# Block attention with routing: the expert choice one step of the pipeline sooner

## The chip, the core and the metric

The kernel runs on one core of a Trainium2 chip. The core has a matrix engine (TensorE, PE in the profile), a vector engine (VectorE, DVE), an activation engine (ScalarE, ACT), a general engine (GpSimd, POOL) and a queue engine (SyncE, SP) that issues transfers. Each engine works through its own list of instructions in order, and semaphores tie the lists together. The metric is the device time of one execution in microseconds (us).

## What is computed

The program is a network of eleven stages over 4096 tokens of width 128. The change touches the second stage, in which an attention layer over blocks of 64 tokens and the routing of the mixture of experts behind it are worked through together. In the reference, `src` is normed tokens for the attention, and the layer's output is added to the running `x`; the mixture then takes the normed new `x`:

```python
# attention inside blocks of 64 tokens, 8 heads of 16
scores = jnp.einsum('bnqhd,bnkhd->bhnqk', q, k) * dk ** (-0.5)
probs = jax.nn.softmax(scores, axis=-1)
out = jnp.einsum('bhnqk,bnkhd->bnqhd', probs, v).reshape(B, S, D)
return out @ Wo + bo
...
# mixture: 64 experts, 8 per token, at most 160 tokens for an expert
gates = jax.nn.softmax(logits, axis=-1)
w_topk, idx_topk = jax.lax.top_k(gates, TOPK)
w_topk = w_topk / denom
rank = jnp.arange(A) - starts[se]
valid = rank < CAPACITY
buf = jnp.zeros((NUM_EXPERTS, CAPACITY, H), x.dtype).at[se, rank].set(x[st], mode='drop')
...
x = x + _L0_attn_ref(_layernorm(x, axis=-1), ...)
x = x + 0.5 * _L0_ffn_ref(_layernorm(x, axis=-1), ...)
```

So each token gets 8 experts (the choice), 8 weights, a rank among the tokens of each chosen expert, and with it a slot in a table of rows. A token's row is written to each of its slots by scatters.

## The kernel before, in words

The stage is written by hand as a software pipeline. `BlockAttention.steps()` runs b from -5 to 21, and each engine has a loop over b in which its part of every running piece stands in a fixed order. A block n of attention is 256 tokens (16 blocks). In step b the scores of block b+2, the queries, keys and values of block b+4, the probabilities of block b and the output of block b-1 are worked on. The routing goes by groups of 512 tokens (8 groups, two blocks each); `group(b, first)` gives the group whose piece with offset `first` falls in step b, so that each piece comes every other step. Before the change the pieces of group g are:

- step 2g+2, DVE: the root for the norm (`dve_root`, L152 to L187); step 2g+3: the normed rows (`dve_rows`, L2132), their transposition on PE into the bank `front` (`pe_front`, L2236) and its copy `xT` on ACT (L2223);
- step 2g+4: the logits on PE (`pe_logits`, L2247), on DVE the centring of the logits (`dve_centre`, L2141 and L2142), the exponential on ACT (L2227), and the gates on DVE (`dve_gates`, L2146 to L2148);
- step 2g+5, DVE: the choice (`dve_choose`, L2153 to L2165) and the weights (`dve_weights`, L2172 to L2176);
- step 2g+6: the ranks on PE (`pe_rank`, L2254 and L2256), the slots on DVE (`dve_slots`, L2182 to L2193), and the scatters on POOL (`pool_send`, L2074): 32 for each of the groups 0 to 2, then 10 and 4 for groups 3 and 4, and none for the last three unless slots are left. Each scatter writes one row for each of 128 tokens.

Even steps thus hold centring, gates and slots, odd steps the rows and the choice. The words used below for the other pieces on DVE, in the order of a step: maxima of the scores (`dve_maxima`, L2395), division (`dve_divide`, L2402 and L2406), values (`dve_values`, L2416), normed block (`dve_rows`, L2387), then at the end the finish (`dve_finish`, L2425, the output of block b-1 added to x), the statistics (`dve_stats`, L2118 and L2121) and, in even steps, the root. On PE the order is scores, queries and keys, turn (`pe_turn`, L2610), ranks, logits, probability strips (L2571), values, front, back (L2628), the block's transposition (L2560), the maxima's transposition, weighing (`pe_weigh`, L2650) and output (L2551). On POOL a step's residual (L2325, which waits for the normed block) stands ahead of the scatters. From step 16 on, each step also works on one group of the shared expert (`dve_gate` L1900, `dve_add` L1906, PE L1932 and L1942).

Of the kernel before, what the change touches and what calls it, by code (L numbers as in the profile page):

```python
# [19 lines left out]
GROUPS = TILES // TPG  # L20
# [12 lines left out]
class Phase:  # L33
# [5 lines left out]
    def __init__(self, nc, name):  # L39
        self.nc, self.name, self.ctx, self.sems = nc, name, ExitStack(), []  # L40
# [480 lines left out]
def lowrank_ffn(nc, c, name, w, cv=None):  # L521
# [4 lines left out]
    with Phase(nc, name) as ph:  # L526
# [105 lines left out]

        @block.tensor
        def _(pe):
            def times_u1(k):
                if k == 0:
# [181 lines left out]
class RoutingApart:  # L818
# [4 lines left out]

    E, K, CAP = 8, 2, 1280
    DEPTH, LATE = 4, 4
# [259 lines left out]
class FullAttention:  # L1085
# [47 lines left out]
    r = None  # L1133
# [862 lines left out]
class Routing(Shared):  # L1996
# [10 lines left out]
    KNOWN = SURE + len(FIRST)  # L2007
    PER = 16 * TPG * K

    def __init__(self, ph, c, m, front, logits, hidden, out, later, kept):  # L2010
        E = self.E
        self.m = m
        self.init_shared(ph, c, later, range(later.first), hidden, out)
        self.front, self.rank, self.logits = front[:, :], front[:, 0:TPG * E], logits[:, 0:TPG * E]
        self.wg = c.gate
        self.row = [ph.sb(f"row{i}", [P, TPG, m.R]) for i in range(self.DEPTH)]
        self.idx = [ph.sb(f"idx{i}", [P, TPG, self.K], U32) for i in range(self.DEPTH)]
        self.full = [ph.sb(f"full{i}", [P, 1], I32) for i in range(self.DEPTH)]
        self.least = ph.sb("leastf", [P, 1])
        self.over = [ph.sb(f"over{i}", [P, 1]) for i in range(len(self.FIRST))]  # L2020
        self.line = [ph.sb(f"line{i}", [1, P]) for i in range(len(self.FIRST))]
        self.most = ph.sb("most", [1, 1])
        self.base = ph.sb("base", [P, E])
        self.lg, self.gates, self.left, self.valid, self.key = (
            ph.sb(n, [P, TPG, E]) for n in ("lg", "gates", "left", "valid", "key"))
        self.top, self.last = ph.sb("top", [P, TPG, 8]), ph.sb("last", [P, TPG, 8])
        self.mx, self.total = ph.sb("rmx", [P, TPG]), ph.sb("total", [P, TPG])
        self.mask = ph.sb("mask", [P, TPG, E], BF16)
        self.before = [ph.sb(f"before{i}", [P, TPG, E], BF16) for i in range(2)]
        self.xT = [ph.sb(f"xT{i}", [P, GT]) for i in range(kept)]  # L2030
        self.st, self.mv = ph.sb("rst", [P, 2, 6]), ph.sb("rmv", [P, TILES, 2])
        self.rsqrt = Rsqrt(ph, c, "rln", TPG)
        (self.shared_in, self.consts, self.stats, self.moments, self.rows_ready, self.fronted, self.xT_ready,
         self.l_done, self.l_ready, self.e_ready, self.steps, self.masked, self.before_ready, self.ranked, self.rank_read, self.idx_ready,
         self.least_ready, self.full_ready) = (
            ph.sem(s) for s in ("shared_in", "rconsts", "rstats", "rmoments", "rows_ready", "fronted", "xT_ready",
                                "l_done", "l_ready", "re_ready", "rsteps", "masked", "before_ready", "ranked", "rank_read", "idx_ready",
                                "least_ready", "full_ready"))
        self.sent = ph.sem("sent")
        self.early = [ph.sem(f"early{i}") for i in range(2)]  # L2040
        self.rest = [ph.sem(f"rest{i}") for i in range(len(self.FIRST))]
        self.over_ready, self.line_in = ph.sem("over_ready"), ph.sem("line_in")
        self.count = 0
# [186 lines left out]

    def pe_front(self, pe, n):
        pe.wait_ge(self.rows_ready, TPG * (n + 1))
        if n >= 2:
            pe.wait_ge(self.rank_read, n - 1)
        for t in range(TPG):
            ins = self.nc.tensor.transpose(self.front[:, t * P:(t + 1) * P], self.row[n % self.DEPTH][:, t, 0:D],  # L2236
                                           self.c.ident[:, :])
        ins.then_inc(self.fronted, 1)
# [11 lines left out]

    def pe_rank(self, pe, n):
        pe.wait_ge(self.before_ready, n + 1)
        pe.wait_ge(self.xT_ready, min(n + 2, GROUPS))
        self.nc.tensor.matmul(self.rank, self.c.ones_b[:, :], self.before[n % 2][:, :, :].rearrange("p t e -> p (t e)"),  # L2254
                              start=True, stop=False)
        self.nc.tensor.matmul(self.rank, self.c.below_b[:, :], self.mask[:, :, :].rearrange("p t e -> p (t e)"),  # L2256
                              start=False, stop=True).then_inc(self.ranked, 1)

class BlockAttention:
# [82 lines left out]
    def pool(self, g, others):  # L2342
        self.norms.pool(g, 0)
        self.pool_setup(g)
        self.norms.pool(g, 1)
        g.wait_ge(*others)
        for b in self.steps():
            for n in (range(2) if b == -5 else (b + 6,)):
                if self.real(n):
                    self.pool_residual(g, n)  # L2350
            if self.group(b, 6) is not None:
                self.r.pool_send(g, self.group(b, 6))

    def sp(self, sp):
        for b in range(-4, self.NB):
            n = b + 4
            if self.real(n):
                sp.wait_ge(self.qkT_ready, 2 * (n + 1))  # L2360
                if n == 0:
                    sp.wait_ge(self.first_made, 3)
                if n == 1:
                    sp.wait_ge(self.made, self.STRIPS_MADE)
                if n >= self.RING:
                    sp.wait_ge(self.e_done, n - self.RING + 1)
                for i in range(4):
                    sp.dma_start(self.qk[n % self.RING][32 * i:32 * i + 16, :, :, :].rearrange("p s x n -> p s (x n)"),
                                 self.qkT[n % 2][32 * i:32 * i + 32, :, :].rearrange("p x n -> p (x n)")
                                 ).then_inc(self.qk_in[n % 2], 16)  # L2370
                sp.dma_start(self.qk[n % self.RING][16:P:32, :, 0, :], self.none[:, :]).then_inc(self.qk_in[n % 2], 16)
            n = b + 2
            if self.real(n):
                sp.wait_ge(self.mt_ready, n + 1)
                sp.dma_start(self.qk[n % self.RING][16:P:32, :, 0, :], self.mxT[n % 2][:, :]
                             ).then_inc(self.mx_in[n % 2], 16)
            if self.group(b, 6) is not None:
                self.r.sp_over(sp, self.group(b, 6))

# [46 lines left out]
    def dve(self, v):  # L2428
        r = self.r
# [2 lines left out]
        self.norms.dve(v, 1)  # L2432
        r.dve_start(v)
        for b in self.steps():
            to_row, to_gate, to_choose, to_slot = (self.group(b, n) for n in (3, 4, 5, 6))
            if self.real(b + 2):
                self.dve_maxima(v, b + 2)
            if to_row is not None:
                r.dve_rows(v, to_row)
            if to_slot is not None:  # L2440
                r.dve_slots(v, to_slot)
            if self.group(b, 7) is not None:
                r.dve_full(v, self.group(b, 7))
            if to_gate is not None:
                r.dve_centre(v, to_gate)
            if self.real(b - 1):
# [185 lines left out]
    def pe_weigh(self, pe, n):  # L2632
# [7 lines left out]
            pe.wait_ge(self.r.xT_ready, self.group(n, 3) + 1)  # L2640
        if self.group(n, 4) is not None:
            pe.wait_ge(self.r.l_ready, self.group(n, 4) + 1)
        if self.group(n, 6) is not None:
            pe.wait_ge(self.r.rank_read, self.group(n, 6) + 1)
        for t in range(2):
            for s in range(2):
                for i in range(4):
                    for k in range(2):
                        rows, at = slice(B * k, B * k + B), (2 * t + s) * B
                        m = self.nc.tensor.matmul(  # L2650
                            self.acc[k][32 * i:32 * i + 32, at:at + B],
                            self.va[n % self.RING][rows, t, 4 * s + i, :], self.pT[n % 2][rows, i, at:at + B],
                            start=True, stop=True, tile_position=(B * k, 32 * i), skip_group_check=True)
# [9 lines left out]
    def pe(self, pe, weights, others):  # L2663
        r = self.r
        for b in self.steps():
# [7 lines left out]
                pe.wait_ge(*others)  # L2673
            if self.real(b - 1):
                self.pe_turn(pe, b - 1)
            if self.group(b, 6) is not None:
                r.pe_rank(pe, self.group(b, 6))
            if self.group(b, 4) is not None:
                r.pe_logits(pe, self.group(b, 4))
            if self.real(b):  # L2680
# [27 lines left out]
def block_attention(nc, c, name, w, m, mats, later):  # L2708


    with Phase(nc, name) as ph:
# [1 line left out]
        bq, bqs, bk = ph.sb("bq", [P, 1]), ph.sb("bqs", [P, 1]), ph.sb("bk", [P, 1])  # L2713
        bv, bo = ph.sb("bv", [P, 2, D]), ph.sb("bo", [P, D])
        at = BlockAttention(ph, c, wq, wk, wv, wo, bqs, bk, bv[:, :, :].rearrange("p t d -> p (t d)"), bo)
        at.r = Routing(ph, c, m, *at.acc, (at.strip[0:2], at.strip[2:4]), (at.fb, at.pb), later, later.first)
        weights, others, ready = ph.sem("weights"), ph.sem("others"), ph.sem("ready")
        OTHERS = 80
        block = ph.block(drained=False)
# [205 lines left out]
def routing_alone(nc, c, name, w, m, mats, kernel, parts, later):  # L2925
# [3 lines left out]
    with Phase(nc, name) as ph:  # L2929
        front, logits = ph.bank("front"), ph.bank("logits")  # L2930
        hidden = [[ph.bank(f"h{i}{j}") for j in range(2)] for i in range(2)]
        r = Routing(ph, c, m, front, logits, hidden, [ph.bank(f"o{i}") for i in range(2)], later, 3)
        c.kz_of[kernel] = nc.dram_tensor(f"{kernel}_kernel", (D, W_KZ), F32, kind="Internal").ap()
        sk = StateKernel(ph, w, c.kz_of[kernel], parts)
        late, c.x_late = c.x_late, False
# [1634 lines left out]
```

## Time and profile before

| what | value |
|---|---|
| three runs | 3459.86, 3448.16, 3460.14 us, median 3459.86 |
| profiled execution | 3459.46 us, of which the span of the core is 3457.8 us |
| busy over the span | PE 2585.4 us, DVE 2033.6, ACT 1367.2, POOL 1780.7 |
| the stage of the change | about 550 to 926 us of the span |

The span is the time from the first to the last instruction in the trace. Busy shares over the whole span say little here, since eleven stages with different limits are averaged; the stage itself has to be read from its own part of the timeline. In the views, "idle before" is the time that an engine stood still ahead of an instruction, and the name behind the arrow is what ended it; "issue" means that nothing in the trace explains the wait, "remote" that the event came from another engine while that engine's instruction had ended before.

### The profile page before, as it was taken

How to read it: one execution, taken by the hardware profiler on the slowest of the kernel's cores; microseconds unless marked ns; L12 is line 12 of the kernel's file. 1: busy time of each engine (PE TensorE's matmuls, PEld its weight loads, DVE VectorE, ACT ScalarE, POOL GpSimd, SP SyncE). 2: the span in 40 equal slices, each digit the busy share in tenths (PEclk: the TensorE clock that was granted, in tenths of full speed). 3: DMA queues.
4: the chain of work that ended last, by engine and by line, in shares of the span. 5: the costliest groups of instructions: out<-in, count | busy, mean ns of one | idle time of the engine just before them, and what ended most of it. 6: DMA issues, size and time to landing. Idle time of an engine off the chain costs nothing. (4 is left out here: it accounts for less than half of the span.)

```text
span 3457.8 us, 68536 instructions
## 1 busy us (share of the span) xinstructions
PE 2585.4 (75%) x24634; PEld 1696.7 (49%) x24634; DVE 2033.6 (59%) x5869; ACT 1367.2 (40%) x2937; POOL 1780.7 (51%) x2004
## 2 busy tenths in 40 slices
PE   2248895544899866899988999573788886999573
PEld 1127883333588634566655555363333332555262
DVE  4365435333533465568874788413899998788313
ACT  1112222111222132436653566333667662666333
POOL 5615772344077431249983123554788885123454
PEclk8669997665799978989998999786899998999796
DMA  9106873111199564401100111122212120111122
GB/s 377 62 1 168 211 186 85 52 59 32 44 228 226 124 200 133 171 19 18 20 10 13 19 26 30 45 83 71 105 49 98 49 98 13 23 23 31 52 80 90
DMA packets 220291, 296.21 MB, mean 86 GB/s; under 512 B 34144, under 2 KB 177023, under 8 KB 213728
## 3 DMA queue, kind: packets, MB, share of 16 engines
q1 hardware_dynamic: 175648, 252.99, 23.3%
q0 software_dynamic: 44352, 39.40, 6.0%
q8 instruction: 174, 2.85, 0.3%
q14 instruction: 117, 0.96, 0.1%
HBM read 183.97 MB, written 102.50 MB: 83 GB/s over the span
## 5 line engine op out<-in xcount | busy, mean ns | idle before, releaser
L3990 POOL TENSOR_TENSOR l3am_db<-l3am_du,l3am_bs 128x1024 f32<-128x1024 f32 x127 | 298.0, 2369 | 38.3 <-DVE l3am_hh L4228 34.5
L4228 DVE TENSOR_TENSOR_SCAN l3am_hh<-l3am_dA,l3am_db 128x1024 f32<-128x1024 f32 x128 | 291.7, 2280 | 0.9 <-ACT l3am_dA L4128 0.8
L1217 POOL TENSOR_TENSOR l2a_pT<-l2a_pT,kept 128x512 int32<-128x512 int32 x213 | 264.4, 1283 | 34.6 <-ACT l2a_pT L1423 34.6
L3243 POOL DMA_INDIRECT l0f_table<-l0f1e_y,l0f1e_idx x128 | 182.2, 1423 | 126.6 <-DVE l0f1e_y L3207 76.0
L3243 POOL DMA_INDIRECT l0f_table<-l0f2e_y,l0f2e_idx x128 | 178.9, 1398 | 124.3 <-DVE l0f2e_idx L3205 79.6
L4359 PE MATMUL l3am_y<-l3am_hc,ident 128*128 128x512 f32 x512 | 242.4, 596 | 0.0
L4128 ACT ACTIVATE l3am_dA<-l3am_dl,l3am_al 128x512 f32<-128x512 f32 x256 | 166.2, 682 | 130.4 <-DVE l3am_hh L4228 126.8
L1304 DVE CUSTOM_DVE_ANT_0 l2a_junk<-l2a_s,addend 128x256 f32<-128x256 f32 x486 | 176.6, 421 | 41.5 <-PE l2a_s L1540 33.0
L1297 DVE TENSOR_REDUCE l3f1a_mx<-l3f1a_s 128x2 f32<-128x512 f32 x243 | 156.4, 684 | 40.5 <-PE l3f1a_s L1540 32.3
L1297 DVE TENSOR_REDUCE l3f2a_mx<-l3f2a_s 128x2 f32<-128x512 f32 x243 | 156.3, 684 | 36.9 <-PE l3f2a_s L1540 32.0
L1423 ACT ACTIVATE l3f2a_pT<-l3f2a_e 128x512 f32<-128x512 f32 x241 | 132.7, 596 | 83.7 <-PE l3f2a_e L1563 81.3
L1423 ACT ACTIVATE l3f1a_pT<-l3f1a_e 128x512 f32<-128x512 f32 x241 | 132.9, 596 | 83.0 <-PE l3f1a_e L1563 81.1
L1563 PE MATMUL l2a_e<-l2a_qk 32*128 32x256 f32 x964 | 163.0, 411 | 1.0 <-DVE l2a_mx L1304 0.8
L1540 PE MATMUL l3f1a_s<-l3f1a_qk 32*128 32x256 f32 x972 | 160.3, 418 | 3.8 <-DVE l3f1a_mx L1297 2.0
L1540 PE MATMUL l3f2a_s<-l3f2a_qk 32*128 32x256 f32 x972 | 157.5, 412 | 2.6 <-DVE l3f2a_mx L1297 1.9
L4236 DVE TENSOR_TENSOR l3am_hc<-l3am_hh,l3am_c 128x1024 f32<-128x1024 f32 x128 | 153.1, 1196 | 7.2 <-PE l3am_c L4352 7.2
L1540 PE MATMUL l2a_s<-l2a_qk 32*128 32x256 f32 x972 | 156.3, 411 | 0.0
L1563 PE MATMUL l3f2a_e<-l3f2a_qk 32*128 32x256 f32 x964 | 155.3, 411 | 0.4 <-DVE l3f2a_mx L1297 0.2
L1563 PE MATMUL l3f1a_e<-l3f1a_qk 32*128 32x256 f32 x964 | 154.6, 410 | 0.9 <-DVE l3f1a_mx L1297 0.6
L2074 POOL DMA_INDIRECT l0f_rows<-l0f1r_row,l0f1r_idx x110 | 109.7, 997 | 86.2 <-DVE l0f1r_idx L2193 53.6
L2074 POOL DMA_INDIRECT l0f_rows<-l0a_row,l0a_idx x110 | 107.4, 976 | 80.2 <-DVE l0a_idx L2193 47.9
L4359 PEld LDWEIGHTS l3am_y<-l3am_hc,ident 128*128 128x128 f32 x512 | 98.6, 193 | 78.2 <-issue 74.4
(890 smaller groups left out, 7010.1 us busy)
## 6 DMA issues: line engine op xcount, KB each, us to landing
l3am_bs<-l3a_b SPq DMA_DIRECT2D x32, 1024.0 KB, 6.5
l0f1m_w<-in_L_ffn_expert_w SPq DMA_DIRECT2D x64, 384.0 KB
l0f2m_w<-in_L_ffn_expert_w SPq DMA_DIRECT2D x64, 384.0 KB
l1a_top<-l1a_kernel SPq DMA_DIRECT2D x16, 1024.0 KB, 12.1
l0f_rows<-blank SPq DMA_DIRECT2D x8, 1930.0 KB, 15.4
l0f1m_w<-in_L_ffn_expert_w SPq DMA_DIRECT2D x64, 192.0 KB
l0f2m_w<-in_L_ffn_expert_w SPq DMA_DIRECT2D x64, 192.0 KB
l3f_rows<-blank SPq DMA_DIRECT2D x8, 1440.0 KB, 11.2
```

The costliest lines, as they stand in the source:

```text
L1217: self.nc.gpsimd.tensor_tensor(t, t, self.kept[:, f // 8 % 2, :].unsqueeze(1).to_broadcast([P, 2, 2 * P]), ALU.mult).then_inc(self.cut_g, 1)
L1297: self.nc.vector.tensor_reduce(self.mx[n % 3][:, t, col:col + 2], self.score_bank(f)[:, :].rearrange("p (h s) -> p h s", h=2), AX_X, ALU.m ...
L1304: m = self.nc.vector.tensor_tensor_reduce(out=self.junk[:, 2 * (f % 2) + q, :], in0=self.score_bank(f)[:, 2 * P * q:2 * P * q + 2 * P], in ...
L1423: self.nc.scalar.activation(self.pT[f % self.NP][:, :], self.prob_bank(f)[:, :], ACT.Exp).then_inc(self.p_ready, 1)
L1540: m = self.nc.tensor.matmul(self.score_bank(f)[:, 2 * P * q:2 * P * q + 2 * P], self.qk[n % 4][rows, s, 0, t * P:(t + 1) * P], self.qk[n % ...
L1563: m = self.nc.tensor.matmul(self.prob_bank(f)[:, 2 * P * q:2 * P * q + 2 * P], self.qk[b % 4][rows, s, 1, kh * P:(kh + 1) * P], self.qk[b ...
L2074: g.indirect_dma_start(out=self.m.rows, out_offset=bass.IndirectOffsetOnAxis(ap=self.idx[u][:, t, j:j + 1], axis=0), in_=self.row[u][:, t, ...
L3243: g.indirect_dma_start(out=tables[p], out_offset=bass.IndirectOffsetOnAxis(ap=idx[u % RING][:, a:a + 1], axis=0), in_=y[u % RING][:, a, :] ...
L3990: G.tensor_tensor(db[n % DB][:, :].rearrange("p (j t) -> p j t", j=CC), du[k % 2][:, :, :], bs[s // QUARTER][:, s % QUARTER, :].unsqueeze( ...
L4128: A.activation(dA[n % 2][:, halves[j]], dl[j][k % 2][:, :], ACT.Exp, scale=al[:, j, s:s + 1]).then_inc(dA_ready, 1)
L4228: V.tensor_tensor_scan(hh[n % HH][:, :], dA[n % 2][:, :], db[n % DB][:, :], 0.0, ALU.mult, ALU.add).then_inc(h_ready, 1)
L4359: T.matmul(yb[j][:, :], c.ident[:, :], hc[n % 2][:, halves[j]], start=(s == 0), stop=(s == N - 1)).then_inc(summed, 1)
```

## The change

The choice and the weights move from the step after the gates into the same step, behind the gates. Ranks, slots and scatters, the transfer of the overflow line on SP (`sp_over`) and its reading on DVE (`dve_full`) move one step forward. Slots now stand in the steps that hold the rows of the next group. Since ranks and the transposed rows share one bank of PSUM, the ranks of group g must now be read by DVE before PE transposes the rows of group g+1; the argument `rank_first` turns the two waits round for this stage and leaves the routing of the first stage as it was.

```diff
@@ Routing
-        if n >= 2:
-            pe.wait_ge(self.rank_read, n - 1)
+        if n >= 2 - self.rank_first:
+            pe.wait_ge(self.rank_read, n - 1 + self.rank_first)
...
-        pe.wait_ge(self.xT_ready, min(n + 2, GROUPS))
+        pe.wait_ge(self.xT_ready, n + 1 if self.rank_first else min(n + 2, GROUPS))
@@ BlockAttention.pool
-            if self.group(b, 6) is not None:
-                self.r.pool_send(g, self.group(b, 6))
+            if self.group(b, 5) is not None:
+                self.r.pool_send(g, self.group(b, 5))
@@ BlockAttention.sp
-            if self.group(b, 6) is not None:
-                self.r.sp_over(sp, self.group(b, 6))
+            if self.group(b, 5) is not None:
+                self.r.sp_over(sp, self.group(b, 5))
@@ BlockAttention.dve
-            to_row, to_gate, to_choose, to_slot = (self.group(b, n) for n in (3, 4, 5, 6))
+            to_row, to_gate, to_choose, to_slot = (self.group(b, n) for n in (3, 4, 4, 5))
...
-            if self.group(b, 7) is not None:
-                r.dve_full(v, self.group(b, 7))
+            if self.group(b, 6) is not None:
+                r.dve_full(v, self.group(b, 6))
@@ BlockAttention.pe_weigh
-        if self.group(n, 6) is not None:
-            pe.wait_ge(self.r.rank_read, self.group(n, 6) + 1)
+        if self.group(n, 5) is not None:
+            pe.wait_ge(self.r.rank_read, self.group(n, 5) + 1)
@@ BlockAttention.pe
-            if self.group(b, 6) is not None:
-                r.pe_rank(pe, self.group(b, 6))
+            if self.group(b, 5) is not None:
+                r.pe_rank(pe, self.group(b, 5))
```

Three places show what moved. In all of them a line number of the changed kernel is one higher than that of the same line before.

The first is DVE at the end of an even step, from the gates (`rmx`, `gates`) to the finish (`x_state<-l0a_back`); `top`, `left`, `mask`, `before` belong to the choice, `total` and the writes to `row` to the weights. Before:

```order
L2146 TENSOR_REDUCE l0a_rmx<-l0a_lg 128x4
L2147 RECIPROCAL l0a_rmx<-l0a_rmx 128x4
L2148 TENSOR_TENSOR l0a_gates<-l0a_lg,l0a_rmx 128x256
L2425 TENSOR_TENSOR x_state<-l0a_back,x_state 128x256
L2118 BN_STATS l0a_rst<-x_state 128x6 x2
```

And with the change:

```order
L2149 TENSOR_TENSOR l0a_gates<-l0a_lg,l0a_rmx 128x256
L2154 MAX l0a_top<-l0a_gates 128x8 x4
L2157 MATCH_REPLACE l0a_left<-l0a_top,l0a_gates 128x64 x4
L2159 TENSOR_SCALAR l0a_mask<-l0a_left 128x256
L2166 TENSOR_TENSOR l0a_before<-l0a_before,l0a_mask 128x64 x4
L2173 TENSOR_REDUCE l0a_total<-l0a_top 128x4
L2174 TENSOR_SCALAR l0a_total<-l0a_total 128x4
L2175 RECIPROCAL l0a_total<-l0a_total 128x4
L2176 TENSOR_TENSOR l0a_row<-l0a_gates,l0a_total 128x4x64
L2177 COPY l0a_row<-token_id 128x4
L2426 TENSOR_TENSOR x_state<-l0a_back,x_state 128x256
```

Choice and weights now stand between the gates and the finish.

The second is DVE in an odd step, from the maxima (`mx`) over the rows to the normed block (`xn`); `valid`, `key`, `last` and `idx` are the slots. Before:

```order
L2395 TENSOR_REDUCE l0a_mx<-l0a_strip 128x2x2 x4
L2132 TENSOR_SCALAR l0a_row<-x_state,l0a_rmv,l0a_rln_y 128x128 x4
L2402 RECIPROCAL l0a_rz<-l0a_back 128x16
L2406 TENSOR_TENSOR l0a_on<-l0a_back,l0a_rz 128x256
L2416 TENSOR_TENSOR l0a_va<-l0a_front,l0a_bv 128x16x16
L2387 TENSOR_SCALAR l0a_xn<-x_state,carried_mv,carried_y 128x128 x2
L2153 MAX l0a_top<-l0a_gates 128x8 x4
```

And with the change:

```order
L2396 TENSOR_REDUCE l0a_mx<-l0a_strip 128x2x2 x4
L2133 TENSOR_SCALAR l0a_row<-x_state,l0a_rmv,l0a_rln_y 128x128 x4
L2183 SCALAR_TENSOR_TENSOR l0a_valid<-l0a_acc,l0a_mask 128x256
L2187 TENSOR_TENSOR l0a_key<-l0a_base,l0a_acc 128x256
L2190 TENSOR_TENSOR l0a_key<-l0a_key,l0a_valid 128x256
L2192 MAX l0a_last<-l0a_key 128x8 x4
L2194 TENSOR_SCALAR l0a_idx<-l0a_last 128x32
L2403 RECIPROCAL l0a_rz<-l0a_back 128x16
L2407 TENSOR_TENSOR l0a_on<-l0a_back,l0a_rz 128x256
L2417 TENSOR_TENSOR l0a_va<-l0a_front,l0a_bv 128x16x16
L2388 TENSOR_SCALAR l0a_xn<-x_state,carried_mv,carried_y 128x128 x2
L2426 TENSOR_TENSOR x_state<-l0a_back,x_state 128x256
```

The slots have come in behind the rows, and nothing stands any more between the normed block and the finish.

The third is PE in an odd step, from the turn (`back<-ident,oU`) to the transposition of the rows (`acc<-ident,row`). Before:

```order
L2610 MATMUL l0a_back<-ident,l0a_oU 128x128 x4
L2571 MATMUL l0a_strip<-l0a_qk 64x64 x32
L2551 MATMUL l0a_front<-l0a_wv,l0a_xnT 32x128 x8
L2236 MATMUL l0a_acc<-ident,l0a_row 128x128 x4
L2628 MATMUL l0a_back<-ident,l0a_on 128x128 x2
```

And with the change:

```order
L2611 MATMUL l0a_back<-ident,l0a_oU 128x128 x4
L2255 MATMUL l0a_acc<-l0a_before,ones_b 128x256
L2257 MATMUL l0a_acc<-l0a_mask,below_b 128x256
L2572 MATMUL l0a_strip<-l0a_qk 64x64 x32
L2552 MATMUL l0a_front<-l0a_wv,l0a_xnT 32x128 x8
L2237 MATMUL l0a_acc<-ident,l0a_row 128x128 x4
L2629 MATMUL l0a_back<-ident,l0a_on 128x128 x2
```

The ranks (`acc<-before`, `acc<-mask`) have moved into the odd step, ahead of the transposition that writes the same bank.

## Rows read from the trace of the kernel before

**Rows 1.** Groups by line, 0 to 1000 us: busy us, mean ns | idle before.

```profile
L2074 POOL DMA_INDIRECT l0f_rows<-l0a_row,l0a_idx x110 | 107.4, 976 | 80.2 <-DVE l0a_idx L2193 47.9 <-issue 32.3
```

**Rows 2.** Waits, 554 to 935 us: total us, times, longest us.

```profile
DVE x_state L2425 <- remote: 105.5, 3, 43.7
```

**Rows 3.** Busy time by stretch; the clock is the last figure but two.

```profile
600.00:640.00 40.00, 32.17 (x1025) 23.35 (x1024) 29.31 (x125) 15.80 (x46) 2.72 (x4) 0.87 0.13 32
640.00:682.00 42.00, 13.38 (x126) 7.42 (x127) 4.69 (x22) 1.99 (x6) 31.97 (x33) 0.51 0.22 75
```

**Rows 4.** Timeline of POOL: start us, us, instruction [idle before].

```profile
641.30 1.08 POOL L2074 DMA_INDIRECT l0f_rows<-l0a_row,l0a_idx  x1 [0.16 <-issue]
...
703.67 0.73 POOL L2325 TENSOR_TENSOR x_state<-x_state,l0a_bo 128x256 f32<-128x256 f32 x1 [9.64 <-DVE l0a_xn L2387]
704.55 1.00 POOL L2074 DMA_INDIRECT l0f_rows<-l0a_row,l0a_idx  x1 [0.15 <-issue]
...
744.22 0.98 POOL L2074 DMA_INDIRECT l0f_rows<-l0a_row,l0a_idx  x1 [0.30 <-issue]
...
765.55 0.99 POOL L2074 DMA_INDIRECT l0f_rows<-l0a_row,l0a_idx  x1 [8.02 <-DVE l0a_idx L2193]
...
826.91 0.97 POOL L2074 DMA_INDIRECT l0f_rows<-l0a_row,l0a_idx  x1 [20.68 <-DVE l0a_idx L2193]
...
858.57 0.97 POOL L2074 DMA_INDIRECT l0f_rows<-l0a_row,l0a_idx  x1 [19.16 <-DVE l0a_idx L2193]
```

**Rows 5.** Timeline of DVE around the first run of scatters.

```profile
661.24 0.42 DVE L2425 TENSOR_TENSOR x_state<-l0a_back,x_state 128x256 f32<-128x256 f32 x1 [19.41 <-remote]
...
687.12 1.42 DVE L2395 TENSOR_REDUCE l0a_mx<-l0a_strip 128x4 f32<-128x256 f32 x4 [22.07 <-PE l0a_strip L2571]
```

**Rows 6.** Timeline of DVE between the second and the third run of scatters.

```profile
749.08 0.42 DVE L2425 TENSOR_TENSOR x_state<-l0a_back,x_state 128x256 f32<-128x256 f32 x1 [43.73 <-remote]
...
752.61 1.42 DVE L2395 TENSOR_REDUCE l0a_mx<-l0a_strip 128x4 f32<-128x256 f32 x4
...
756.57 0.59 DVE L2153 MAX8 l0a_top<-l0a_gates 128x8 f32<-128x64 f32 x4
...
760.26 0.42 DVE L2425 TENSOR_TENSOR x_state<-l0a_back,x_state 128x256 f32<-128x256 f32 x1
...
761.40 1.38 DVE L2395 TENSOR_REDUCE l0a_mx<-l0a_strip 128x4 f32<-128x256 f32 x4
762.70 0.41 DVE L2182 SCALAR_TENSOR_TENSOR l0a_valid<-l0a_acc,l0a_mask 128x256 f32<-128x256 f32 x1
...
764.67 0.42 DVE L2141 TENSOR_REDUCE l0a_rmx<-l0a_acc 128x4 f32<-128x256 f32 x1
```

**Rows 7.** Timeline of PE behind the second run; logits of step 14.

```profile
749.70 0.82 PE L2571 MATMUL l0a_strip<-l0a_qk 32*64 32x64 f32 x33 [0.44 <-issue]
...
752.32 1.12 PE L2610 MATMUL l0a_back<-ident,l0a_oU 128*128 128x128 f32 x4
...
855.45 1.81 PE L2247 MATMUL l0a_acc<-gate,l0f2m_xT 128*128 128x64 f32 x8
```

**Rows 8.** Timeline of DVE, steps 3 and 4, ahead of all scatters.

```profile
614.08 0.42 DVE L2425 TENSOR_TENSOR x_state<-l0a_back,x_state 128x256 f32<-128x256 f32 x1 [3.60 <-PE l0a_back L2551]
...
615.23 1.39 DVE L2395 TENSOR_REDUCE l0a_mx<-l0a_strip 128x4 f32<-128x256 f32 x4
617.31 0.42 DVE L2141 TENSOR_REDUCE l0a_rmx<-l0a_acc 128x4 f32<-128x256 f32 x1 [0.70 <-PE l0a_acc L2247]
...
621.74 0.43 DVE L2425 TENSOR_TENSOR x_state<-l0a_back,x_state 128x256 f32<-128x256 f32 x1 [0.58 <-PE l0a_back L2551]
```

**Rows 9.** Timeline, steps 14 and 15, and the stage's last instruction on DVE.

```profile
866.26 0.42 DVE L2425 TENSOR_TENSOR x_state<-l0a_back,x_state 128x256 f32<-128x256 f32 x1 [4.43 <-PE l0a_back L2551]
...
876.06 0.42 DVE L2425 TENSOR_TENSOR x_state<-l0a_back,x_state 128x256 f32<-128x256 f32 x1 [0.34 <-PE l0a_back L2551]
...
925.23 0.69 DVE L1906 SCALAR_TENSOR_TENSOR x_state<-l0a_back,x_state 128x512 f32<-128x512 f32 x1 [0.87 <-PE l0a_back L1942]
```

More of the change, by code:

```diff
@@ L2008, with __init__ @@
     PER = 16 * TPG * K
-    def __init__(self, ph, c, m, front, logits, hidden, out, later, kept):
+    def __init__(self, ph, c, m, front, logits, hidden, out, later, kept, rank_first):
         E = self.E
+        self.rank_first = int(rank_first)
         self.m = m
@@ L2715, in block_attention @@
         at = BlockAttention(ph, c, wq, wk, wv, wo, bqs, bk, bv[:, :, :].rearrange("p t d -> p (t d)"), bo)
-        at.r = Routing(ph, c, m, *at.acc, (at.strip[0:2], at.strip[2:4]), (at.fb, at.pb), later, later.first)
+        at.r = Routing(ph, c, m, *at.acc, (at.strip[0:2], at.strip[2:4]), (at.fb, at.pb), later, later.first, True)
         weights, others, ready = ph.sem("weights"), ph.sem("others"), ph.sem("ready")
@@ L2931, in routing_alone @@
         hidden = [[ph.bank(f"h{i}{j}") for j in range(2)] for i in range(2)]
-        r = Routing(ph, c, m, front, logits, hidden, [ph.bank(f"o{i}") for i in range(2)], later, 3)
+        r = Routing(ph, c, m, front, logits, hidden, [ph.bank(f"o{i}") for i in range(2)], later, 3, False)
         c.kz_of[kernel] = nc.dram_tensor(f"{kernel}_kernel", (D, W_KZ), F32, kind="Internal").ap()
```

## The prediction

> **What bounds the kernel now.** I read the groups by line for the part up to 1000 us first, then the waits of the changed stage, then busy time by stretch, then the timelines of POOL, DVE and PE. The groups show the cost that the change moves: 110 scatters, 0.976 us each, about 107 us of POOL [rows 1]. The waits of the stage show who pays for them: DVE's finish waited 105.5 us in only 3 instances, the longest 43.7, for events that came late although their senders had ended [rows 2]. Busy time by stretch shows why. Between 600 and 640 us PE has 1025 matmul records at a granted clock of 0.87 of full speed; from 640 to 682, the first run of scatters, it has 126, and the clock falls to 0.51 [rows 3]. I call such a run of scatters a burst. While one lasts PE stands almost still, and its length is simply a part of the stage.
>
> The timeline of POOL gives the bursts [rows 4]. In the second the first scatter starts at 704.55 and the 32nd at 744.22, so they follow each other by 39.67 / 31 = 1.28 us, and the burst ends at 744.22 + 0.98 = 745.20: 40.65 long. By the same pace the others run from 641.30 to about 682, from 765.55 to 806.2, from 826.91 to 839.4 (10 scatters) and from 858.57 to 863.4 (4). Start to start they lie 63.25, 61.00, 61.36 and 31.66 us apart. Take the 40.65 away and some 20 to 23 us of work between two long bursts are left. That remainder is what the change can lengthen or shorten.
>
> In the remainder DVE has the word. After the second burst DVE starts the finish at 749.08 and from there to the start of the third burst at 765.55 its list runs through with no wait between the finish and the slots [rows 6]. What DVE does inside a burst, on the other hand, is covered. Before the change a burst begins at the end of an even step, so it covers that step's gates; in the first burst also the finish at 661.24, the statistics and the root, after which the maxima waited 22.07 us for PE [rows 5].
>
> **The change part by part.** No arithmetic is added or removed. What moves, with the price of each bundle on DVE, start to start [rows 6]:
>
> - maxima, rows, division, values, normed block: 752.61 to 756.57, 3.96;
> - choice and weights: 756.57 to 760.26, 3.69;
> - finish and statistics: 760.26 to 761.40, 1.14; with the root in even steps 749.08 to 752.61, 3.53;
> - slots: 762.70 to 764.67, 1.97; maxima alone 761.40 to 762.70, 1.30.
>
> An even step without scatters takes from its maxima to the end of its gates 615.23 to 621.74 less 0.58 of waiting, that is 5.93, with 0.70 of waiting for the logits in it [rows 8]. The move of `sp_over` and `dve_full` to an earlier step is costed at nothing: SP and the read of one line have a whole step for it. If that cover were gone, it would be the 0.2 us or so of a small DVE instruction.
>
> *First burst.* It now follows step 5 instead of step 6. Counted from 615.23, the start of the maxima of step 4: 5.93 + 3.69 (choice) + 3.53 (finish, statistics, root) = 13.15, so step 5 begins at 628.4. Step 5 has 3.96 and the slots 1.97 = 5.93 up to the normed block, which releases the residual; behind the residual the first scatter starts 704.55 − 703.67 = 0.88 later [rows 4]. 628.4 + 5.93 + 0.88 = 635.2 against 641.30: **−6.1**. The scatters cannot go sooner, although slots now are early in the step, since POOL's residual stands ahead of them and waits for the normed block.
>
> *The long bursts.* Now the burst begins at the end of an odd step, so what follows it is the whole even step, in the open: centring, exponential, gates, choice. Let E be the burst's end. The finish comes at 749.08 − 745.20 = E+3.9 [rows 6], the statistics end at E+5.0. The scores on PE end at 749.70 + 0.82 = 750.52, E+5.3 [rows 7], so the maxima start there. The centring would follow 617.31 − 615.23 = 2.08 later [rows 8], at E+7.4, were the logits there. But on PE the turn stands ahead of them; it ended at 752.32 + 1.12 = 753.44, E+8.2, and the logits took 1.81 us in a stretch at the lower clock [rows 7], half of that (0.9) would be their time at the higher level. I take 1.4, as the clock has just fallen in the burst: centring at E+9.6, a **new wait of 2.2**. From there as without scatters: the gates end at E + 9.6 + 5.93 − 2.08 = E+13.4, the choice at 17.1, finish, statistics and root at 20.6, the odd step's 5.93 at 26.6, and the next burst starts 0.88 later, about E+27.5. So a cycle is 40.65 + 27.5 = 68.2. That makes first to second 68.2 − 63.25 = **+4.9** and second to third 68.2 − 61.00 = **+7.2**. From the third to the fourth no residual is left ahead of the scatters, and of the 2.66 that the 3.96 hold behind the maxima I take 1.6 off (an estimate; between 0 and 2.66) for division, values and normed block: 66.6 − 61.36 = **+5.2**.
>
> *The short bursts.* Behind the 10 scatters I drop the new wait, as PE is held for 12.5 us only: 12.5 + 27.5 − 1.6 − 2.2 = 36.2 against 31.66, **+4.5**. For the last I compare with the finish of step 15, 876.06 − 858.57 = 17.5 behind the burst's start [rows 9]. In it the finish of step 14 came at 866.26, 2.9 behind the burst, and 9.8 were left. With the change the same 2.9 bring the finish of step 13. Behind it come 1.14, step 14 up to the gates (5.93 and another 0.9 for logits at the lower clock, 6.8; without maxima and with no wait it would be 3.9), choice 3.7, finish to root 3.5, rows and slots 3.0, the full line and the division about 1.0, and PE's own 3.60 ahead of a finish behind which no choice stands [rows 8]: 22.8 instead of 9.8, **+13**.
>
> *The tail.* Steps 16 to 21 hold the shared expert. The stage's last DVE instruction at 925.23 had waited 0.87 for PE's product [rows 9], so PE bounds that end, and the slots that leave the last steps free nothing. Even steps get 3.7 more in front of the shared gates, odd ones 3.7 less. I take **+2**, bounds −2 and +6.
>
> Sum: −6.1 + 4.9 + 7.2 + 5.2 + 4.5 + 13 + 2 = **+30.7**. The profiled execution took 3459.46, and the median of the three runs is 3459.86, so the sum carries over as it is: 3459.5 + 30.7 = 3490. Bounds of this case: if the new waits vanish, 2.2 go three times, step 14 takes its 3.9 (−2.9), the tail gives its −2 (−4), and the two gaps without a residual take 2.66 off instead of 1.6 (−2.1); with 3490 − 15.6 that is 3474. If PE stays at the lower clock through every even step, 2 to 3 us more in each of five: 3506.
>
> The Trainium skill speaks against this reading of bursts: "SBUF — State Buffer", section "Who interferes with whom", says that transfers never compete with a compute engine and that TensorE waits for nobody there. By that rule the bursts would hold nobody and have no cover to lose. This trace disagrees, with 126 against 1025 matmul records in stretches of 42 and 40 us [rows 3], whatever path the disturbance takes.
>
> **The rivals.**
>
> *Only the lost cover counts.* The new waits lie beside DVE work after all, and PE catches up with its short list during the choice. That is the low bound, 3474, and behind the last burst the 3.60 of PE's own wait goes too: 3470. For it: the finish in step 4 waited only 0.58 for PE [rows 8], so PE is near. Against: after a burst PE starts late and at the lower clock [rows 3, 7].
>
> *Nothing moves.* Bursts and PE's recovery set the stage, DVE's order doesn't: 3460. For it: 105.5 us of the finish's waits are waits for PE's events [rows 2]. Against: from 749.08 to the third burst DVE's chain has no gap that could take 3.69 more [rows 6].
>
> *Faster.* A burst in the odd step holds PE at another place in its list. If PE gets far enough within it to do scores, turn and logits of the even step, then maxima, centring, gates and even choice go under the burst as the finish, statistics and root did in the first [rows 5]. That needs about 190 matmuls in a burst where the first had 126 [rows 3]; from there on, about 15 us go from each of three long cycles: 3490 − 45 = 3445, with a first burst 6 sooner in full about 3440.
>
> *No engine is held.* By the rule of the page two steps would cost only the slots and the added serial end: some 2 a pair for DVE, +6 over three pairs, 3466.
>
> **How the numbers follow.** 0.66 for the forecast, 0.14 for the lost cover alone, 0.09 for no movement, 0.07 for faster, 0.04 for bursts that hold nobody. The likeliest time is 3490. Its own range is 3474 to 3506; to leave out no more than 2 in 10 the range goes down to 3458, past the cases at 3470, 3466 and 3460, and up to 3508 for one more us at each end of the stage. A difference of 0.5%, 17 us, is about what a measurement of this kernel can tell from no change. Faster by more than that has the 0.07. Within it lie 0.14 + 0.09 + 0.04 and 0.05 of the forecast's low end, 0.32. Slower has the remaining 0.61.
>
> **What would show it.** The first burst should start near 635 us; the long ones should lie some 68 us apart, the fourth 66 behind the third, the fifth 36 behind the fourth. In even steps after a burst DVE's centring should wait some 2 us for the logits of L2247, and the choice should run straight into the finish; the finish of odd steps should wait for PE, with no choice in front. The stage should end near 956 instead of 926. What would make it wrong: matmul records in a burst that rise well above 126, gates that end inside one, or scatters that follow each other by another pace than 1.28 us.

## The result and the profile after

The changed kernel takes 3494.23 us, median of nine runs (3480.46 to 3502.26), against 3457.89 of ten runs before. The ratio is 1.0106, 95% interval 1.0086 to 1.0127: about 36 us slower by the medians. The forecast was 3490, its range 3458 to 3508.

The profiled execution took 3478.38, less than any timed run. Its stage is the place to read the change: from the first DVE instruction of the stage to the last addition of the shared expert it lasts 410.22 us (546.68 to 956.90) instead of 373.84 (551.39 to 925.23). The stage's first finish comes 42.5 to 47.1 us behind its first instruction in the executions below, ahead of all that the change touches. So I also count from the finish of step 3 on: 345.2 instead of 311.1, **+34.0**. The two profiled totals differ by 18.9 only: what stands ahead of the stage took 4.7 less and what stands behind it 12.8 less in this execution, in stages that the change leaves alone. The next stage's first DVE instruction follows the last addition by 9.03 in both; some expectations below count up to there (382.9 and 419.2).

The scatters in the groups by line cost what they cost in [rows 1]:

```profile
L2075 POOL DMA_INDIRECT l0f_rows<-l0a_row,l0a_idx x110 | 107.4, 977 | 81.4 <-DVE l0a_idx L2194 49.0 <-issue 32.5
```

The waits of the stage, 554 to 965 us (total, times, longest), answer to [rows 2]:

```profile
DVE x_state L2426 <- remote: 91.5, 2, 46.2
DVE x_state L2426 <- PE l0a_back L2552: 34.1, 6, 14.9
DVE x_state L2426 <- issue: 18.7, 1, 18.7
DVE l0a_rmx L2142 <- PE l0a_acc L2248: 13.8, 7, 2.9
```

The finish still waits for three long bursts (two "remote", one "issue"). Nearly new is the last row: the centring waits for the logits, 13.8 us in 7 instances, where before it waited once, for 0.70 [rows 8].

Busy time ahead of the first burst and in it, with the columns of [rows 3]:

```profile
600.00:632.00 32.00, 22.94 (x724) 16.19 (x706) 24.97 (x109) 11.34 (x35) 1.46 (x2) 0.84 0.14 34
632.90:673.50 40.60, 12.19 (x127) 7.08 (x126) 1.16 (x5) 1.03 (x4) 31.15 (x32) 0.56 0.22 76
```

A burst holds PE as before: 127 matmul records, clock 0.56. The first scatter of each burst on POOL's timeline, beside [rows 4]:

```profile
632.90 1.08 POOL L2075 DMA_INDIRECT l0f_rows<-l0a_row,l0a_idx  x1 [0.16 <-issue]
...
700.86 1.00 POOL L2075 DMA_INDIRECT l0f_rows<-l0a_row,l0a_idx  x1 [0.15 <-issue]
...
769.16 1.00 POOL L2075 DMA_INDIRECT l0f_rows<-l0a_row,l0a_idx  x1 [0.15 <-issue]
...
835.78 0.97 POOL L2075 DMA_INDIRECT l0f_rows<-l0a_row,l0a_idx  x1 [25.92 <-DVE l0a_idx L2194]
...
871.32 0.97 POOL L2075 DMA_INDIRECT l0f_rows<-l0a_row,l0a_idx  x1 [23.04 <-DVE l0a_idx L2194]
```

They lie 67.96, 68.30, 66.62 and 35.54 us apart. What stands between the second and the third is to be seen on DVE's timeline, beside [rows 6]:

```profile
746.06 0.42 DVE L2426 TENSOR_TENSOR x_state<-l0a_back,x_state 128x256 f32<-128x256 f32 x1 [46.16 <-remote]
...
751.21 0.42 DVE L2142 TENSOR_REDUCE l0a_rmx<-l0a_acc 128x4 f32<-128x256 f32 x1 [2.62 <-PE l0a_acc L2248]
...
755.10 0.61 DVE L2154 MAX8 l0a_top<-l0a_gates 128x8 f32<-128x64 f32 x4
...
758.80 0.41 DVE L2426 TENSOR_TENSOR x_state<-l0a_back,x_state 128x256 f32<-128x256 f32 x1
...
764.68 0.42 DVE L2183 SCALAR_TENSOR_TENSOR l0a_valid<-l0a_acc,l0a_mask 128x256 f32<-128x256 f32 x1
```

The even step stands in the open: 2.62 us of waiting for the logits, the gates, the choice from 755.10 to 758.80, and at once the finish, whose product PE had ended at 755.5.

### The profile page after: what moved, and what is told of

It reads as the page before. It is cut to its first block and busy times, and to the rows that moved or that the text cites. A ratio compares the mean times of both kernels' runs of the same rounds, so it can differ in the third digit from the quotient of the medians.

```text
span 3476.7 us, 68537 instructions
## 1 busy us (share of the span) xinstructions
PE 2587.8 (74%) x24634; PEld 1698.5 (49%) x24634; DVE 2036.6 (59%) x5869; ACT 1366.3 (39%) x2937; POOL 1779.6 (51%) x2004
## 5 line engine op out<-in xcount | busy, mean ns | idle before, releaser
L1217 POOL TENSOR_TENSOR l2a_pT<-l2a_pT,kept 128x512 int32<-128x512 int32 x213 | 264.2, 1298 | 30.5 <-ACT l2a_pT L1423 30.5
L2572 PE MATMUL l0a_strip<-l0a_qk 32*64 32x64 f32 x2048 | 59.4, 278 | 104.8 <-issue 83.9
```

Source lines behind the costliest of these rows:

```text
L1217: self.nc.gpsimd.tensor_tensor(t, t, self.kept[:, f // 8 % 2, :].unsqueeze(1).to_broadcast([P, 2, 2 * P]), ALU.mult).then_inc(self.cut_g, 1)
```

## The experiments

The table holds what the traces gave, in us: the first burst counted from the finish of step 3, the distances of the bursts, the rest from the start of the last burst to the last addition, and the whole from the finish of step 3. The ratio is the total against the kernel before, with its 95% interval; "one execution" stands where only the traced one was run. "Bare" means without the scatters of this stage. Each row comes from one trace. Steps 1 to 3, which are alike in all twelve kernels, took 18.0 to 19.8 us in them, so differences of some 2 us prove nothing.

| kernel | first burst | distances | rest | whole | ratio |
|---|---|---|---|---|---|
| before | 27.2 | 63.25, 61.00, 61.36, 31.66 | 66.7 | 311.1 | |
| changed | 21.2 | 67.96, 68.30, 66.62, 35.54 | 85.6 | 345.2 | 1.0106 (1.0086 to 1.0127) |
| e1 choice alone | 30.1 | 64.69, 62.88, 60.78, 32.11 | 74.9 | 325.4 | 1.0031 (1.0018 to 1.0043) |
| e2 scatters put back | 30.7 | 65.02, 63.38, 62.36, 32.81 | 72.6 | 326.9 | 1.0034 (1.0019 to 1.0050) |
| e4 choice last | 21.7 | 68.49, 68.38, 66.71, 36.19 | 89.6 | 351.1 | 1.0095 (1.0064 to 1.0126) |
| e5 changed, scatters ahead of residual | 19.6 | 68.18, 67.97, 68.15, 34.84 | 84.0 | 342.7 | one execution |
| e6 before, scatters ahead of residual | 25.1 | 62.71, 61.84, 61.33, 31.68 | 66.5 | 309.2 | 0.9996 (0.9978 to 1.0014) |
| before, bare | | | | 168.4 | one execution |
| changed, bare | | | | 195.3 | one execution |
| e1 bare | | | | 196.7 | one execution |
| e7 changed, bare, filled in odd steps | | | | 198.7 | one execution |
| e8 changed, bare, filled in even steps | | | | 226.2 | one execution |

My theory at the start was that of the prediction: the place of the bursts is what costs, since they lose what they covered. The rival was that the new order on DVE costs by itself.

**e1.** The choice alone moved, from the kernel before:

```diff
-            to_row, to_gate, to_choose, to_slot = (self.group(b, n) for n in (3, 4, 5, 6))
+            to_row, to_gate, to_choose, to_slot = (self.group(b, n) for n in (3, 4, 4, 6))
```

> From the kernel before, the choice and weights alone moved behind the gates; ranks, slots and scatters stay. Theory (what costs is the place of the bursts, since the even step behind a burst loses its cover): bursts stay at the end of even steps and now also cover the choice, so nothing is lost; the 3.69 us leave the odd step, but there PE's output ended at 758.9 in the trace of before, so a long cycle gets at most 1.3 us shorter. Stage 0 to 5 us shorter than the 382.9 of before, total within 0.3% of before. Rival (the choice between gates and finish is what costs, because it holds the finish and with it PE): stage longer by 10 us or more.

The theory missed, and the rival's figure of 10 us or more came: the stage got 15.3 us longer up to the next one (14.3 from step 3 to the last addition), with every burst at its old place. Its reason, that the choice holds the finish and PE with it, is not shown by that, and e4 speaks against it. The distances of the bursts hardly moved (+1.4, +1.9, −0.6, +0.4); the loss lies ahead of them (+2.9) and behind the last (+8.2). DVE's timeline of this kernel after its second burst shows why nothing was gained there:

```profile
763.13 0.42 DVE L2425 TENSOR_TENSOR x_state<-l0a_back,x_state 128x256 f32<-128x256 f32 x1 [41.05 <-remote]
...
774.52 0.42 DVE L2425 TENSOR_TENSOR x_state<-l0a_back,x_state 128x256 f32<-128x256 f32 x1 [3.01 <-PE l0a_back L2551]
...
777.72 0.42 DVE L2182 SCALAR_TENSOR_TENSOR l0a_valid<-l0a_acc,l0a_mask 128x256 f32<-128x256 f32 x1 [0.67 <-PE l0a_acc L2256]
```

The 3.69 us of the choice left the odd step, and a wait of 3.01 for PE's output took their place in front of the finish.

**e2.** The whole change, but the scatters issued a step later again, and not before the centring of that step:

```diff
         g.wait_ge(self.idx_ready, n + 1)
+        if self.rank_first:
+            g.wait_ge(self.l_ready, min(n + 2, GROUPS))
...
-            if self.group(b, 5) is not None:
-                self.r.pool_send(g, self.group(b, 5))
+            if self.group(b, 6) is not None:
+                self.r.pool_send(g, self.group(b, 6))
```

> From the changed kernel, the scatters alone put back: issued in the step after the slots again, and not before the centring of that step. Theory (place of the bursts): bursts cover gates, choice and weights again, gaps between long bursts of about 19 to 22 us as before instead of 27.5, stage 382 to 395 us instead of 419, total back to 3455 to 3470. Rival (DVE's order and the serial end of the even step cost): gaps stay at 25 us or more, stage at 410 or more, total 3485 or more.

In between: 390.7 to the last addition, 399.8 to the next stage; gaps (distance less 40.7) of 24.3, 22.7 and 21.7. With one and the same order on DVE, the place of the bursts makes 345.2 − 326.9 = 18.3 us. The other 15.8 of the 34.0 stay when the scatters go back. So the theory covers half of the loss, and the slots' move costs next to nothing beside that of the choice (326.9 against 325.4 in e1).

**e3.** Both kernels without this stage's scatters:

```diff
+        if self.bare:
+            columns = (0,) * TPG
         for t in range(TPG):
             for j in range(columns[t]):
                 self.pool_scatter(g, n, t, j, self.early[n % 2])
```

> The kernel before without this stage's scatters (the rows of the experts are left as cleared). Theory: the stage gives back the whole length of the five bursts, less what they covered: 382.9 less 139 of bursts plus some 5 us of gates (and in the first burst finish to root, 5) that lay in each long one, 260 to 275 us. Rival (the bursts hide much more than DVE's 2 us of gates): 290 or more.

> The changed kernel without this stage's scatters, to be compared with the same of before. Theory (lost cover): without bursts there is no cover to lose; of the 36 us between the two stages only the tail's 6 and 1 us for each pair of steps are left, stage 6 to 16 us longer than that of the bare kernel before. Rival (the serial chain of the even step costs, bursts or not): 25 us or more longer.

The first came out below both of its ranges; in the second the theory missed and the rival's 25 us or more came. The bare kernel before needs 229.6 to the last addition (237.9 to the next stage): the bursts add 311.1 − 168.4 = 142.7, a little more than their own 139.4, so on balance they covered nothing. And the bare changed kernel is 28.5 longer by the whole stage (258.2), 26.9 from step 3: the order on DVE costs without any burst. Where, the waits of DVE show (total, times, longest), here from 650 to 760 us of the bare kernel before:

```profile
DVE x_state L2428 <- PE l0a_back L2554: 3.7, 6, 1.4
```

and 650 to 770 us of the bare changed kernel:

```profile
DVE x_state L2429 <- PE l0a_back L2555: 18.0, 5, 4.2
DVE l0a_rmx L2145 <- PE l0a_acc L2251: 5.6, 4, 2.1
```

The finish now waits 3.6 us on average for PE's output in each of five odd steps. In the bare kernel before it waited at most 0.64 in the same odd steps. So I formed a new theory: in an odd step DVE is done early and waits for PE, and the choice had filled that wait; in an even step there is none to fill, and the choice counts in full. Three runs tell it from its rivals.

**e1, bare.** The choice alone, without scatters (the two edits above together):

> The kernel before without scatters, choice and weights moved behind the gates, ranks and slots left where they were. Theory (the choice in the odd step filled DVE's wait for PE's output, and in the even step nothing is there to fill): a pair of steps grows by 2.5 to 3.5 us, stage 250 to 260 us against 229.6 of the bare kernel before and 258.2 of the bare changed one, so that the choice alone carries most of the 28.5 between them. Rival (the earlier slots and the ranks ahead of the transposition carry it): stage 240 or less.

196.7 from step 3, 260.6 to the last addition (0.6 above the range), as much as the whole change within what single executions can tell. The choice alone makes all of the loss that needs no burst. With it the waits of the finish are back, here from 650 to 770 us:

```profile
DVE x_state L2428 <- PE l0a_back L2554: 18.7, 5, 4.2
```

**e7 and e8.** Eight more additions of 128x256 on DVE in the bare changed kernel, once in odd steps ahead of the finish (e7), once in even steps at the same place of the list (e8):

```diff
+    def dve_fill(self, v):
+        for i in range(8):
+            self.step(v, self.nc.vector.tensor_tensor(self.junk[:, :, :], self.gates[:, :, :], self.gates[:, :, :], ALU.add))
...
+            if to_slot is not None:
+                r.dve_fill(v)
             if self.real(b - 1):
                 self.dve_finish(v, b - 1)
```

(e8 has `to_gate` in place of `to_slot`.)

> The changed kernel without scatters, with eight more additions of 128x256 on DVE (some 3.6 us) in each odd step of a group, between normed block and finish, where the choice stood before. Theory (there DVE waits 2.6 to 3.3 us for PE's output, which the choice used to fill): the added work disappears in that wait but for 0.3 to 1.0 us a time, stage 2 to 9 us longer than the 258.2 of the bare changed kernel. Rival (DVE is simply the bound, a wait less is no cover): 3.6 us each, stage 25 us or more longer.

> The changed kernel without scatters, with the same eight additions on DVE, but in the even steps, between the weights and the finish. Theory (an even step has no wait of DVE that work could fill, its finish waits for nothing and the choice already stands there): each of the eight costs its whole length, 3.5 us, stage 24 to 30 us longer than the 258.2 of the bare changed kernel. Rival (PE's chain has slack to give in both kinds of step): under 10 us, like the odd steps' 2 to 3.

e7 is 3.4 longer from step 3 (1.8 by the whole stage, where 2 to 9 were expected), e8 31.0 (33.6, where 24 to 30 were expected); both lie just outside the theory's ranges and far from the rivals'. The same additions, 28.4 us of DVE work in e7 and 27.2 in e8, in the groups by line of e7

```profile
L2130 DVE TENSOR_TENSOR l0a_junk<-l0a_gates 128x256 f32<-128x256 f32 x64 | 28.4, 443 | 1.9
```

are nearly free in odd steps and cost all of their length, and some more in the tail, in even ones. The waits of the finish say it once more, 650 to 770 us of e7:

```profile
DVE x_state L2434 <- PE l0a_back L2562: 1.7, 3, 0.8
```

and 650 to 790 us of e8:

```profile
DVE x_state L2434 <- PE l0a_back L2562: 18.1, 5, 4.2
```

The 18.0 us shrink to 1.7 where the additions stand in the wait, and stay where they stand elsewhere.

**e4.** In the changed kernel, choice and weights behind everything else of their step:

```diff
             if to_gate is not None:
                 r.dve_gates(v, to_gate)
-            if to_choose is not None:
-                r.dve_choose(v, to_choose)
-                r.dve_weights(v, to_choose)
             if self.real(b - 1):
                 self.dve_finish(v, b - 1)
...
             elif self.shared(b - 1) is not None:
                 r.dve_add(v, r.later.first - 1)
+            if to_choose is not None:
+                r.dve_choose(v, to_choose)
+                r.dve_weights(v, to_choose)
```

> From the changed kernel, choice and weights put behind the finish, the statistics, the root and the shared expert's part of the same step. Theory (DVE's list is serial in the even step, and PE is not what waits): the gaps between long bursts stay within 1.5 us of 27.5, and only the tail gains, the 3 to 6 us by which PE waited there for the shared gates behind the choice; stage 404 to 408 us instead of 410.2. Rival (the choice costs because it holds the finish and PE's turn behind it, 2.0 us in step 9): each pair of steps gets 2 us or more shorter, stage 395 or less.

The distances stayed within 0.7 of the changed kernel's, so holding back the finish and PE's turn is not what costs. That part held. The rest did not gain, it lost 4.0. In the tail the two waits of PE for the shared gates ahead of L1932, 3.49 and 1.29 in the changed kernel, are gone, but PE now waits twice for the choice itself, ahead of the ranks, 4.07 and 4.06. On PE's timeline of e4 the first of them:

```profile
915.16 0.39 PE L2255 MATMUL l0a_acc<-l0a_before,ones_b 128*128 128x256 bf16 x1 [4.07 <-DVE l0a_before L2166]
```

DVE's timeline of e4 after its second burst:

```profile
748.59 0.42 DVE L2426 TENSOR_TENSOR x_state<-l0a_back,x_state 128x256 f32<-128x256 f32 x1 [0.58 <-PE l0a_back L2552]
...
752.11 0.60 DVE L2154 MAX8 l0a_top<-l0a_gates 128x8 f32<-128x64 f32 x4
```

Without the choice in front, the finish of the even step waits 0.58 for PE, as in [rows 8]; that is all the cover that an even step has.

**e5 and e6.** On POOL, the scatters of a step ahead of its residual, in the changed kernel (e5) and in the one before (e6, with offset 6):

```diff
+            if self.group(b, 5) is not None:
+                self.r.pool_send(g, self.group(b, 5))
             for n in (range(2) if b == -5 else (b + 6,)):
                 if self.real(n):
                     self.pool_residual(g, n)
-            if self.group(b, 5) is not None:
-                self.r.pool_send(g, self.group(b, 5))
```

> From the kernel before, the scatters of a step put ahead of the residual on POOL, so that a burst starts behind the slots and not behind the normed block. Theory (what DVE does inside a burst is free): the first two gaps lose what now lies inside, centring to normed block, about 2 us each, and come to the 20.4 of the third; stage 3 to 5 us shorter than the 373.8 of before, total not to be told from before. Rival (PE is what sets the gaps): cycles of 63.2 and 61.0 as before, or longer, since PE then stops earlier in its list.

> From the changed kernel, the scatters of a step put ahead of the residual on POOL, so that a burst starts behind the slots instead of behind the normed block. Theory (starting a burst sooner only moves PE's work from ahead of it to behind it, as it did in the kernel before, where the sum of the first two cycles stayed within 0.3 us): the first burst some 2 us sooner, cycles within 1.5 us of 68.0 and 68.3, stage 407 to 411 us. Rival (division, values and normed block then lie under the burst for nothing): first two cycles of 66 or less.

In e6 the first burst came 2.1 sooner and the next distances stayed (62.71 and 61.84; their sum is 0.3 above that of before). The expectation of 2 us a gap was wrong. The finish that in the first burst of before lay inside it [rows 5] now waited through the burst:

```profile
684.29 0.43 DVE L2425 TENSOR_TENSOR x_state<-l0a_back,x_state 128x256 f32<-128x256 f32 x1 [42.54 <-remote]
```

I read this so: a burst that begins earlier catches PE earlier in its list (in e6 the weighing starts 1.9 to 2.2 us behind the burst's start, in the first two of before within 0.5 of it), and what DVE does under it is paid back by what PE has still to do behind it. In e5, as it was expected there, the same: first burst 1.6 sooner, first two distances within 0.4, the third 1.5 longer and the fourth 0.7 shorter, the whole 2.5 shorter. No version here beats the kernel before clearly: e6 is 2.0 shorter from step 3, and its total can't be told from before.

## Why the prediction held, and where its reasons did not

- **First burst.** Forecast 635.2 − 614.08 = 21.1 behind the finish of step 3; measured 632.90 − 611.72 = 21.2. Gain 6.0, forecast 6.1.
- **Long bursts.** Forecast 68.2, 68.2, 66.6; measured 67.96, 68.30, 66.62. The wait for the logits was put at 2.2 and measured 2.62 to 2.91.
- **Short bursts.** Forecast 36.2; measured 35.54. From the last burst to the finish of step 15 I had 30.5; it took 901.64 − 871.32 = 30.3.
- **The tail** is the term that was mis-sized: +2, bounds −2 and +6, measured (956.90 − 901.64) − 49.17 = +6.1. The step that failed is that PE bounds that end and the choice in front of the shared gates costs little. PE's timeline in the tail shows it waiting for those gates, and then for the slots' reading of the bank that ranks and rows share:

```profile
917.12 2.83 PE L1932 MATMUL l0a_strip<-l0a_xT,l0f2m_sw 128*128 128x512 f32 x4 [3.49 <-DVE l0a_gT_shared L1900]
...
923.27 1.08 PE L2237 MATMUL l0a_acc<-ident,l0a_row 128*128 128x128 f32 x4 [2.89 <-DVE l0a_key L2187]
```

  The first wait is the choice: in e4, where the choice stands behind the shared gates, it is gone. The second has one of 2.44 on the rows as its counterpart before, so it adds little. Without scatters the tail grows by 5.2 too (50.1 to 55.3), so bursts have no part in it. That e4 gained nothing there, since PE then waited for the choice at the ranks, leaves open how much any place in those steps would cost.
- **The sum**: −6.0 + 4.7 + 7.3 + 5.3 + 3.9 + 12.8 + 6.1 = +34.1 against +30.7.
- **The reason** that I gave for the distances, a lost cover of the bursts, was half of it. Each distance was worked out by laying the pieces of DVE's list end to end behind a burst, and these pieces hold both effects: before, the odd step behind a burst contained the choice in the place of a wait; now the even step behind it has the choice in the open, and the odd step's wait lies in the next burst. So the numbers came out, while the words named one cause where there are two. The runs separate them: without bursts the order alone costs 26.9, all of it by the choice (e1 bare); with bursts at their old place 15.8 are left, and the scatters add 326.9 − 195.3 = 131.6 instead of 142.7, which I read as cover: the choice then lies under them (e2); with the scatters a step sooner 34.0. The wait of 3.60 in front of the odd step's finish stood in [rows 8], and I used it for the last burst only.
- **Rivals.** That nothing moves, or that bursts reach further into PE's list (98 to 127 records in every long burst of both kernels, not 190), is refuted. That no engine is held is refuted by PE itself: in each of these bursts it stood idle for 25 to 28 us for which the trace shows nothing that it waited for, and without the scatters the stage is 142.7 shorter. The rule of the Trainium skill from which I drew this rival ("SBUF — State Buffer", section "Who interferes with whom") speaks of the ports of SBUF; these runs contradict what I made of it, that a burst holds nobody, and whether the ports have a part in it they don't show. That the new waits vanish is refuted by the 13.8 us of waits for logits.

## What to carry to other kernels

Before a piece of work is moved on a full engine, look at what its old place hides, not only at how the new place looks: a piece that shows no wait behind it may be standing in one, and the same step without the piece (here the steps ahead of the first group) shows how long that wait is. An equal piece of work put at either place of the list, as in e7 and e8, prices a place in two runs: 3.4 against 31.0 us for the same 28 us. And a sum that comes out does not prove its reason; leaving out the suspected cause altogether (the bare kernels) does.

## What was not expected of the hardware

I expected a run of scatters to give back in cover some of what it takes. Over the stage it did so only where the choice lay under it: 110 scatters with bursts of some 139 us in all add 128.7 in e1 and 131.6 in e2, but 142.7 in the kernel before and 149.9 in the changed one. What PE got done in a long burst differed: 98 to 127 matmul records in 41 us in the kernels before and changed and in e4 to e6, but 54 to 84 in e1 and e2, against some 940 to 1080 in the 40 us ahead of the first burst. Its place in PE's list does not explain that, as every long burst began within 2.2 us of PE's weighing; what does is not shown.

By which path the scatters hold PE, no run here tells. One trail lies in the DMA view of the kernel before: of the transfers marked "instruction", the queue q8 shows 8 packets in the 40.7 us ahead of the first burst and 1 in the burst. That can be a cause, or only follow from the few instructions that ran.
